# Eleven tables of a DLRM tower selected by matmul for every sample, and the steps around them re-ordered

## The chip, the cores and the metric

The kernel runs on one core of a Trainium2 chip. The metric is the time of one execution on the device, in microseconds (us). The kernel before was timed three times: 109.31 us median, 108.23 to 109.44. Engines: PE (TensorE), DVE (VectorE), ACT (ScalarE), POOL (GpSimd, which issues the gathers) and SP (which issues most other transfers).

## The reference

512 samples, 26 embedding tables of 128-element rows and a bottom output. Twelve tables have 1000 rows. Each sample's 27 vectors (bottom output first) are multiplied with each other, the 351 products above the diagonal and the bottom output go through three layers.

```python
e = jnp.stack([tbl_0[ids[:, 0]], ..., tbl_25[ids[:, 25]]], axis=1)           # 512 x 26 x 128
all_emb = jnp.concatenate([bottom[:, None, :], e], axis=1)                    # 512 x 27 x 128
gram = jnp.einsum('bfd,bgd->bfg', all_emb, all_emb)
z = gram[:, _TRIU_I, _TRIU_J]                                                 # 512 x 351
h = jnp.concatenate([z, bottom], axis=1)
h = jnp.maximum(h @ W_top1 + b_top1, 0.0)                                     # 479 -> 512
h = jnp.maximum(h @ W_top2 + b_top2, 0.0)                                     # 512 -> 256
y = h @ W_top3                                                                # 256 -> 1
```

## The kernel before

The samples are four tiles of 128 (t = 0 to 3). `embT` holds, for every sample, 32 slots of its transposed vectors: slot 0 the bottom output, then the tables that are selected by matmul, then the gathered ones.

**Selected tables ("one-hot", o0 to o10).** SP loads a whole table into `raw` (four buffers; a load waits until DVE has made the low parts of the table four before). PE spreads the ids over partitions (`spread_ids`, L539), ACT writes them to `idb` twice (`less`), DVE compares them with row numbers: four picks a table (L655), each 125 x 1024, into `pick`, of which there is one buffer, so a pick waits until PE has used the pick of the table before. ACT rounds the table to `hi`, DVE subtracts to `lo` (`low_parts`, L660), and PE multiplies both with the picks, 16 matmuls a table (L431, L433), each over 512 samples. ACT moves the result to `embT` (L614). With `FULL = 10`, table 9 is selected in its step o9 for tiles 0 and 1 alone (256 columns), and the step `l0` (`late`) selects tables 9 and 10 for tiles 2 and 3 (32 matmuls of 256 columns). Table 10 of tiles 0 and 1 is gathered.

**Gathered tables.** POOL issues one indirect DMA a table and tile (L386), 62 in all, one about every 1.3 us, into `emb`, four slots to a quad. Tiles 0 and 1 have 16 of them (four quads of four), tiles 2 and 3 have 15. PE transposes a quad (`turn_quad`, L424: q12 is quad 2 of tile 1) once all its gathers have landed and its PSUM bank is free, and DVE or ACT moves it to `embT` (`move_turned`, L614). `r0` turns the bottom output.

**Behind them.** `gram(t)` (L476) makes the products of a tile, 128 matmuls in the trace; it needs every slot of the tile moved, the pad slots 27 to 31 set to zero (`pad`, L673) and the banks it writes moved out. `m` steps (`move_pair`, L628) copy the products to `pairs`, 40 pieces a tile, shared by DVE and ACT; `pairs` must be cleared first (L684). `m00` is the first part of tile 0's copies and `m01` the rest, `CUTS` says where an engine's pieces are cut. The last tile's first pieces (`HEAD = 8`) are copied in halves, the first half as soon as half of gram 3 is done (`move_heads`). `a` steps are the four blocks of layer 1 of a tile (`a20` is block 0 of tile 2), `b` layer 2, `c` layer 3 with DVE's copy to `y` (L732). ReLUs are ACT's; those of tile 2 come in two parts, blocks below `EARLY` at once, the others behind `RELU_AFTER` pieces of tile 3's copies. The q2x quads write banks that hold tile 0's products, so they wait until all of tile 0 has been copied.

Each engine runs its part of one list of steps in order; nothing is scheduled by a program:

```python
ORDER = """
    o0 o1 q00 o2 q01 o3 q02 o4 r0 q03 o5 q10 o6 q11 o7 o8 o9
    q12 q13 g0 m00 l0 m01 g1 m10 q20 q21 m11 q22 a00 a01 a02 q23 a03 g2 m2 b0 q30 a10 a11 a12 a13 q31 c0 b1 q32
    a20 c1 a21 q33 a22 g3 m3 a23 zt b2 zh z1 z2 c2
"""
```

`zt`, `zh`, `z1`, `z2` are the last tile's layers. SP sends the four parts of the layer-1 weights behind the turns of o5, o6, o7 and o8 (`FULL - PAIR_CHUNKS - 1 + c`).

Of the kernel before, what the change touches and what calls it, by code (L numbers as in the profile page):

```python
# [36 lines left out]
FULL = 10  # L37
# [8 lines left out]
EARLY = 3  # L46
# [162 lines left out]
def build(nc, bottom, ids, ids_onehot, tables, w1_pairs, w1_bottom, b1, w2, b2, w3, out):  # L209
    ctx = ExitStack()  # L210
    with ctx:
# [190 lines left out]
        def _(pe):  # L402
# [59 lines left out]
            def gram(t):  # L462
                wait_turns(pe, last_turn(t) if t else turn("onehot", 0, FULL - 1))
                pe.wait_ge(s_pad, t + 1)
# [135 lines left out]
        def move_turned(copy, n, step, t, i, done):  # L600
            src = all_ps[:, BANK[n], :, :]
            if step == "quad":
                slots = quad_slots(t, i)
# [41 lines left out]
        def _(dve):  # L645
            def one_hot(k, first, end):

                dve.wait_ge(s_less, k + 1)
                for c in range(first, end):
# [5 lines left out]
                    nc.vector.tensor_scalar(pick[:, c], idb[:, k % IDBS], rowid[:, c:c + 1], None,  # L655
# [226 lines left out]
```

## Time and profile before

| | |
|---|---|
| median of 3 runs | 109.31 us |
| profiled execution, its own time | 109.74 us |
| its span, first to last instruction | 107.9 us |
| PE busy | 98.6 us (91%) |
| DVE busy | 78.2 us (72%) |
| ACT busy | 70.2 us (65%) |
| POOL busy | 65.1 us (60%) |
| gathers | 62, 1037 ns each |
| chain that ended last | POOL 46%, PE 26%, issue 14%, DVE 8%, DMA 4% |

The page of the profile shows where each engine is busy in 40 slices of the span, 2.7 us each:

```profile
PE   5799999998979979999999979899997999993992
PEld 1338888876768858888999969799995999982991
DVE  6999999997929994999988769804983231886111
ACT  4394699888696979475248769944984204898121
POOL 3777787777778777777777777777776600000000
```

A digit is the busy share of a slice in tenths. The chain is followed back from the last instruction, at each step to what released it. The granted clock of PE is 1.00 over the whole span. A timeline row that ends in brackets tells how long the engine stood before it and for whom; where that engine had long been done, it was another, often a DMA.

### The profile page before, as it was taken

The page shows a single profiled execution, that of the slowest core. Times are in us where ns is not written, and L with a number is a line of the kernel's source. Part 1 is how long each engine was busy: PE and PEld are TensorE (multiplying, and loading weights), DVE is VectorE, ACT ScalarE, POOL GpSimd, SP SyncE. Part 2 cuts the span into 40 slices and gives each one's busy share as a digit, 9 for nine tenths or more (in the row PEclk, how much of TensorE's full clock was granted, in tenths as well). Part 3 has the DMA queues.
Part 4 walks back from the last instruction along what each step waited for, and adds up shares of the span by engine and source line. Part 5 has one row for each costly group of instructions (what it writes and reads, how often), then busy time and mean ns, then how long its engine had stood idle before and what let it go on. Part 6 is the DMA issues. An engine that isn't in the chain of part 4 may idle for free.

```text
span 107.9 us, 2635 instructions
## 1 busy us (share of the span) xinstructions
PE 98.6 (91%) x1031; PEld 83.9 (78%) x1031; DVE 78.2 (72%) x168; ACT 70.2 (65%) x171; POOL 65.1 (60%) x69
## 2 busy tenths in 40 slices
PE   5799999998979979999999979899997999993992
PEld 1338888876768858888999969799995999982991
DVE  6999999997929994999988769804983231886111
ACT  4394699888696979475248769944984204898121
POOL 3777787777778777777777777777776600000000
PEclk9999999999999999999999999999999999999999
DMA  1689999999772865355422228122111110000000
GB/s 29 197 235 235 217 241 231 252 241 237 172 220 59 230 160 146 48 147 137 137 56 70 56 46 246 49 61 70 52 49 49 49 24 6 0 12 0 0 0 1
DMA packets 6087, 12.05 MB, mean 112 GB/s; under 512 B 2040, under 2 KB 3052, under 8 KB 6074
## 3 DMA queue, kind: packets, MB, share of 16 engines
q1 hardware_dynamic: 4068, 7.79, 28.5%
q0 software_dynamic: 1984, 4.07, 15.4%
q8 instruction: 8, 0.13, 0.5%
q14 instruction: 5, 0.04, 0.1%
q10 hardware_dynamic: 22, 0.02, 0.1%
HBM read 11.87 MB, written 0.00 MB: 110 GB/s over the span
## 4 chain that ended last, share of the span: by engine, by line
POOL 46%; PE 26%; issue 14%; DVE 8%; DMA 4%
POOL emb L386 46%; PE all_ps L489 10%; DVE pairs L628 6%; PE all_ps L476 5%; PE all_ps L517 4%; DMA emb<-in_tbl,idx 2%; PE all_ps L485 2%; PE all_ps L424 2%; DMA idx<-in_ids 2%; PE all_ps L588 2%; PE all_ps L524 1%; DVE embT L614 1%; PE all_ps L595 0%; DVE y L744 0%; DVE y L732 0%
## 5 line engine op out<-in xcount | busy, mean ns | idle before, releaser
L386 POOL DMA_INDIRECT emb<-in_tbl,idx x62 | 64.3, 1037 | 20.2 <-issue 18.6
L431 PE MATMUL all_ps<-pick,hi 125*128 125x512 f32 (+1 forms) x96 | 34.8, 371 | 0.1
L433 PE MATMUL all_ps<-pick,lo 125*128 125x512 f32 (+1 forms) x96 | 34.0, 364 | 0.0
L655 DVE TENSOR_SCALAR pick<-idb,rowid 125x1024 fp32r<-125x1024 f32 x40 | 28.6, 760 | 4.4 <-PE all_ps L433 4.4
L628 DVE COPY pairs<-all_ps 27x128 f32<-27x128 f32 (+10 forms) x86 | 23.0, 267 | 10.7 <-PE all_ps L476 8.0
L628 ACT COPY pairs<-all_ps 27x128 f32<-27x128 f32 (+9 forms) x90 | 22.2, 247 | 9.8 <-PE all_ps L476 7.7
L614 ACT COPY embT<-all_ps 128x512 f32<-128x512 f32 (+1 forms) x20 | 17.6, 936 | 7.1 <-PE all_ps L433 6.6
L431 PEld LDWEIGHTS all_ps<-pick,hi 125*128 125x128 f32 x96 | 18.1, 188 | 4.0 <-issue 0.8
L433 PEld LDWEIGHTS all_ps<-pick,lo 125*128 125x128 f32 x96 | 18.1, 189 | 2.8
L489 PE MATMUL all_ps<-pairs,w1p 128*128 128x128 f32 x128 | 16.4, 275 | 0.0
L489 PEld LDWEIGHTS all_ps<-pairs,w1p 128*128 128x128 f32 x128 | 15.3, 192 | 0.0
L476 PE MATMUL all_ps<-embT 128*59 128x54 f32 x512 | 14.7, 218 | 0.0
L476 PEld LDWEIGHTS all_ps<-embT 128*59 128x59 f32 x512 | 14.2, 134 | 0.5 <-ACT embT L614 0.2
L769 ACT CAST hi<-raw 125x1024 fp32r<-125x1024 f32 (+1 forms) x13 | 12.0, 929 | 3.1 <-DMA raw<-in_tbl 3.1
L660 DVE TENSOR_TENSOR lo<-raw,hi 125x1024 fp32r<-125x1024 f32 (+1 forms) x13 | 13.6, 1048 | 0.0
L424 PE MATMUL all_ps<-ident,emb 128*128 128x128 f32 x62 | 9.3, 276 | 2.8 <-DMA emb<-in_tbl,idx 2.2
L424 PEld LDWEIGHTS all_ps<-ident,emb 128*128 128x128 f32 x62 | 7.0, 141 | 4.7 <-issue 3.3
L614 DVE COPY embT<-all_ps 128x512 f32<-128x512 f32 (+1 forms) x7 | 4.6, 663 | 4.8 <-PE all_ps L424 4.8
L485 PE MATMUL all_ps<-botT,w1b 128*128 128x128 f32 x32 | 6.3, 285 | 1.8 <-DVE pairs L628 1.8
L758 ACT COPY idb<-all_ps 125x512 f32<-125x512 f32 x11 | 6.8, 614 | 1.7 <-PE all_ps L539 1.7
L759 ACT ACTIVATE idb<-all_ps 125x512 f32<-125x512 f32 x11 | 6.9, 627 | 0.0
L517 PE MATMUL all_ps<-h,w2s 128*128 128x128 f32 x48 | 6.1, 281 | 0.8 <-DVE y L732 0.6
(41 smaller groups left out, 53.1 us busy)
## 6 DMA issues: line engine op xcount, KB each, us to landing
raw<-in_tbl SPq DMA_DIRECT2D x10, 448.0 KB
w1p<-in_w_pairs SPq DMA_DIRECT2D x4, 256.0 KB
emb<-in_tbl,idx POOLq DMA_INDIRECT x62, 3.5
raw<-in_tbl SPq DMA_DIRECT2D x10, 52.0 KB
w2s<-in_w SPq DMA_DIRECT2D x1, 512.0 KB
raw<-in_tbl SPq DMA_DIRECT2D x2, 224.0 KB
bot<-in_bottom SPq DMA_DIRECT2D x1, 256.0 KB, 9.4
w1b<-in_w_bottom SPq DMA_DIRECT2D x1, 256.0 KB
```

The lines of the kernel that those rows point to most:

```text
L386: pool.indirect_dma_start(emb[:, t % 2, slot - FIRST_GATHERED, :], None, tables[f], bass.IndirectOffsetOnAxis(ap=idx[:, t, f:f + 1], axis= ...
L424: last = nc.tensor.transpose(all_ps[:, BANK[n], k, :], emb[:, t % 2, slot - FIRST_GATHERED, :], ident[:])
L431: nc.tensor.matmul(acc, hi[:, k % SPLITS, chunk, :], pick[:, c, half, first:end], start=(c + half == 0), stop=False)
L433: last = nc.tensor.matmul(acc, lo[:, k % SPLITS, chunk, :], pick[:, c, half, first:end], start=False, stop=(chunk == CHUNKS - 1))
L476: last = nc.tensor.matmul(product_banks(t)[left * SLOT:left * SLOT + PAIR_ROWS, m // IN_BANK, at:at + PAIR * NF], two.rearrange("p b s -> ...
L489: last = nc.tensor.matmul(acc, w1p[:, c, n * P:(n + 1) * P], pairs[:, c, t * P:(t + 1) * P], start=False, stop=(c == PAIR_CHUNKS - 1))
L517: last = nc.tensor.matmul(h2_ps[:, n, :], w2s[:, k, n * P:(n + 1) * P], h1[:, t % 2, k, :], start=(k == 0), stop=(k == N1 - 1))
L614: copy(dst, src).then_inc(done, 1)
L628: copy(dst.rearrange("p g (k m) -> p g k m", k=BANKS)[:, :, banks], src.rearrange("p k m g -> p g k m")[:, :, banks]).then_inc(done, 1)
L655: nc.vector.tensor_scalar(pick[:, c], idb[:, k % IDBS], rowid[:, c:c + 1], None, ALU.is_equal).then_inc(s_pick, 1)
L660: nc.vector.tensor_tensor(split_chunks(lo[:, k % SPLITS], k, step), split_chunks(raw[:, k % RAWS], k, step), split_chunks(hi[:, k % SPLITS ...
L769: nc.scalar.copy(split_chunks(hi[:, k % SPLITS], k, step), split_chunks(raw[:, k % RAWS], k, step)).then_inc(s_hi, 1)
```

## The change

- `FULL` goes from 10 to 11: table 9 is selected for all samples in o9, table 10 in a new step o10 for tiles 0 and 1 and in `l0` for tiles 2 and 3 (16 matmuls instead of 32). All tiles now have 15 gathers, 60 in all, and the last quad of every tile has three slots. q12 stands between o8 and o9. Table 10's picks are half as wide, four in o10 and four behind it for `l0`.
- The selectors are written in two parts, two of the four clears of `pairs` and pad 1 stand behind gram 0 in DVE's order, pads 2 and 3 behind gram 1, pad 0 is ACT's at the start.
- q33 is transposed to two banks and moved by DVE (two slots) and ACT (one slot, `s_lastquad`).
- c0 stands ahead of q31, c1 behind q33, and a22 behind gram 3 with a23; `EARLY` is 2, `RELU_AFTER` 10; three fill matmuls of zeros (`f3`) stand behind b2. `CUTS` gives ACT 8 pieces of tile 0 ahead of the late copy instead of 14.

```diff
-FULL = 10
+FULL = 11
-EARLY = 3
+EARLY = 2
+FILLS = 3
...
-    q12 q13 g0 m00 l0 m01 g1 m10 q20 q21 m11 q22 a00 a01 a02 q23 a03 g2 m2 b0 q30 a10 a11 a12 a13 q31 c0 b1 q32
-    a20 c1 a21 q33 a22 g3 m3 a23 zt b2 zh z1 z2 c2
+    q13 g0 m00 l0 m01 g1 m10 q20 q21 m11 q22 a00 a01 a02 q23 a03 g2 m2 b0 q30 a10 a11 a12 a13 c0 q31 b1 q32
+    a20 a21 q33 c1 g3 m3 a22 a23 zt b2 f3 zh z1 z2 c2
...
+LAST_QUAD, SPLIT_QUAD, SECOND_BANK = (LAST, QUADS - 1), 2, 5
...
-RELU_AFTER = 6
+RELU_AFTER = 10
 HEAD = 8
-CUTS = {0: (20, 14), 1: (10, 10)}
+HEADED = (3,)
+CUTS = {0: (20, 8), 1: (10, 10)}
...
+                if (t, q) == LAST_QUAD:
+                    wait_emptied(pe, n - 1)
                 for k, slot in enumerate(slots):
-                    last = nc.tensor.transpose(all_ps[:, BANK[n], k, :], emb[:, t % 2, slot - FIRST_GATHERED, :], ident[:])
+                    bank = SECOND_BANK if (t, q) == LAST_QUAD and k >= SPLIT_QUAD else BANK[n]
+                    last = nc.tensor.transpose(all_ps[:, bank, k, :], emb[:, t % 2, slot - FIRST_GATHERED, :], ident[:])
...
-                pe.wait_ge(s_pad, t + 1)
+                if t:
+                    pe.wait_ge(s_pad, t)
+                else:
+                    pe.wait_ge(s_pad0, 1)
+                if t == LAST:
+                    pe.wait_ge(s_lastquad, 1)
...
+            def late_one_hot(k):
                 dve.wait_ge(s_less, k + 1)
-                dve.wait_ge(s_turn, turn("onehot", 0, FULL - 1) + 1)
+                first = LATE_TILES * P
+                if k == FULL:
+                    dve.wait_ge(s_turn, turn("onehot", 0, FULL - 1) + 1)
+                    first = 0
                 for c in range(CHUNKS // 2):
-                    nc.vector.tensor_scalar(pick[:, c, :, 0:LATE_TILES * P], idb[:, k % IDBS, :, LATE_TILES * P:B], rowid[:, c:c + 1],
-                                            None, ALU.is_equal).then_inc(s_pick, 1)
+                    nc.vector.tensor_scalar(pick[:, c, :, first:first + B - LATE_TILES * P], idb[:, k % IDBS, :, LATE_TILES * P:B],
+                                            rowid[:, c:c + 1], None, ALU.is_equal).then_inc(s_pick, 1)
...
+            selectors(0, AHEAD + 1)
...
-            for c in range(PAIR_CHUNKS):
-                nc.vector.memset(pairs[:, c, :], 0.0).then_inc(s_clear, 1)
+            selectors(AHEAD + 1, ONEHOT)
+            clear(0, PAIR_CHUNKS // 2)
...
-                if step == "onehot":
-                    if i == 2:
-                        pad(0)
...
                 if step == "gram" and t == 0:
-                    for later in range(1, TILES):
+                    pad(1)
+                    clear(PAIR_CHUNKS // 2, PAIR_CHUNKS)
+                    dve.wait_ge(s_clear, PAIR_CHUNKS)
+                if step == "gram" and t == 1:
+                    for later in range(2, TILES):
                         pad(later)
-                    dve.wait_ge(s_clear, PAIR_CHUNKS)
...
+            nc.scalar.copy(embT[:, 0:P, NF:SLOT], zeros[:, 0:P].unsqueeze(2).to_broadcast([P, P, SLOT - NF])).then_inc(s_pad0, 1)
...
+                    if step == "quad" and (t, i) == LAST_QUAD:
+                        act.wait_ge(s_turn, n + 1)
+                        move_last_slots(nc.scalar.copy)
```

On DVE, around the copies of tile 0 and tile 1 (`pairs<-all_ps`), the order was before (embT MEMSETs are the pads, line numbers are those of the kernel each row comes from):

```order
L614 COPY embT<-all_ps 128x128x4 [waits s_turn]
L673 MEMSET embT 128x128x5 x3
L628 COPY pairs<-all_ps 27x4x32 [waits s_gram,s_clear]
L628 COPY pairs<-all_ps 27x4x32 x2
...
L628 COPY pairs<-all_ps 8x4x32 [waits s_pairD]
L628 COPY pairs<-all_ps 27x4x32 [waits s_gram]
L628 COPY pairs<-all_ps 27x4x32 x2
```

and is now:

```order
L705 MEMSET embT 128x128x5
L702 MEMSET pairs 128x512 x2
L653 COPY pairs<-all_ps 27x4x32 [waits s_gram,s_clear]
L653 COPY pairs<-all_ps 27x4x32 x2
...
L653 COPY pairs<-all_ps 8x4x32 [waits s_pairD]
L705 MEMSET embT 128x128x5 [waits s_gram]
L705 MEMSET embT 128x128x5
L653 COPY pairs<-all_ps 27x4x32 [waits s_gram]
L653 COPY pairs<-all_ps 27x4x32 x2
```

Pads 2 and 3 moved from ahead of tile 0's copies to behind them, and two clears came in ahead of them. On PE, between gram 2 and gram 3 (L476 and L489 are gram, L485 and L498 the first matmul of a layer-1 block, L424 and L432 a quad, L517 and L530 layer 2, L524 and L537 layer 3), before:

```order
L485 MATMUL all_ps<-botT,w1b 128x128 [waits s_h1,s_pairA,s_pairD]
L489 MATMUL all_ps<-pairs,w1p 128x128 x4
L524 MATMUL all_ps<-h,w3s 1x128 [waits s_h2]
L524 MATMUL all_ps<-h,w3s 1x128
L485 MATMUL all_ps<-botT,w1b 128x128
L489 MATMUL all_ps<-pairs,w1p 128x128 x4
L424 MATMUL all_ps<-ident,emb 128x128 [waits s_gather_3_3,s_turnD]
L424 MATMUL all_ps<-ident,emb 128x128 x3
L485 MATMUL all_ps<-botT,w1b 128x128
L489 MATMUL all_ps<-pairs,w1p 128x128 x4
L476 MATMUL all_ps<-embT 59x54 [waits s_rest,s_pairD,s_pad,s_pairA,s_turnA,s_turnD]
```

and now:

```order
L498 MATMUL all_ps<-botT,w1b 128x128 [waits s_h1,s_pairA,s_pairD]
L502 MATMUL all_ps<-pairs,w1p 128x128 x4
L498 MATMUL all_ps<-botT,w1b 128x128
L502 MATMUL all_ps<-pairs,w1p 128x128 x4
L432 MATMUL all_ps<-ident,emb 128x128 [waits s_turnD,s_gather_3_3]
L432 MATMUL all_ps<-ident,emb 128x128 x2
L537 MATMUL all_ps<-h,w3s 1x128 [waits s_h2]
L537 MATMUL all_ps<-h,w3s 1x128
L489 MATMUL all_ps<-embT 59x54 [waits s_rest,s_lastquad,s_pairD,s_pad,s_pairA,s_turnA,s_turnD]
```

c1 moved behind q33, a22 left the place ahead of the gram, and the gram waits for `s_lastquad`.

On PE, where the last selected step ends and gram 0 begins (L433 and L441 are the last select matmuls, L424 and L432 quads, L476 and L489 the gram), before:

```order
L433 MATMUL all_ps<-pick,lo 128x256
L424 MATMUL all_ps<-ident,emb 128x128 [waits s_gather_1_2,s_turnA]
L424 MATMUL all_ps<-ident,emb 128x128 x3
L424 MATMUL all_ps<-ident,emb 128x128 [waits s_gather_1_3,s_less]
L424 MATMUL all_ps<-ident,emb 128x128 x3
L476 MATMUL all_ps<-embT 59x54 [waits s_pad,s_turnA]
L476 MATMUL all_ps<-embT 59x54 x63
```

and now:

```order
L441 MATMUL all_ps<-pick,lo 128x256
L432 MATMUL all_ps<-ident,emb 128x128 [waits s_gather_1_3,s_less]
L432 MATMUL all_ps<-ident,emb 128x128 x2
L489 MATMUL all_ps<-embT 59x54 [waits s_pad0,s_turnA,s_turnD]
L489 MATMUL all_ps<-embT 59x54 x63
```

One quad of three transposes is left between the last select matmul and gram 0, where two quads of four stood; q12 went ahead of o9.

## Rows read from the trace of the kernel before

**Rows 1.** Chain that ended last, in order of time: start us, us, what

```profile
66.20 2.55 DMA emb<-in_tbl,idx
```

**Rows 2.** Timeline of PE, one-hot stage: start us, us, engine, line, out<-in, count, idle

```profile
24.92 0.63 PE L424 MATMUL all_ps<-ident,emb 128*128 128x128 f32 x4 [0.36 <-DMA emb<-in_tbl,idx]
...
29.07 0.60 PE L411 MATMUL all_ps<-ident,bot 128*128 128x128 f32 x4
30.37 0.63 PE L424 MATMUL all_ps<-ident,emb 128*128 128x128 f32 x4 [0.69 <-ACT embT L614]
...
31.30 0.40 PE L431 MATMUL all_ps<-pick,hi 125*128 125x512 f32 x1
...
35.32 0.48 PE L431 MATMUL all_ps<-pick,hi 125*128 125x512 f32 x1
...
39.86 0.63 PE L424 MATMUL all_ps<-ident,emb 128*128 128x128 f32 x4 [0.61 <-DMA emb<-in_tbl,idx]
...
40.79 0.40 PE L431 MATMUL all_ps<-pick,hi 125*128 125x512 f32 x1
...
48.06 0.28 PE L431 MATMUL all_ps<-pick,hi 125*128 125x256 f32 x1
...
50.51 1.04 PE L424 MATMUL all_ps<-ident,emb 128*128 128x128 f32 x8
51.48 3.71 PE L476 MATMUL all_ps<-embT 128*59 128x54 f32 x128
```

**Rows 3.** Gathers 15 and 23 (L386), one answer each: duration, start, time to landing

```profile
L386 POOL DMA_INDIRECT emb<-in_tbl,idx x1: 946/946/946, 21.9 to 21.9; - x1
...
DMA to landing us min/median/max: 5.8/5.8/5.8
...
L386 POOL DMA_INDIRECT emb<-in_tbl,idx x1: 1527/1527/1527, 33.7 to 33.7; - x1
...
DMA to landing us min/median/max: 5.2/5.2/5.2
```

**Rows 4.** Timeline of PE, from gram 2 to the last layer 1

```profile
70.56 3.68 PE L476 MATMUL all_ps<-embT 128*59 128x54 f32 x128
...
82.58 2.02 PE L517 MATMUL all_ps<-h,w2s 128*128 128x128 f32 x16 [0.61 <-DVE y L732]
...
88.27 0.39 PE L485 MATMUL all_ps<-botT,w1b 128*128 128x128 f32 x2
...
89.48 3.68 PE L476 MATMUL all_ps<-embT 128*59 128x54 f32 x128
...
99.16 0.49 PE L485 MATMUL all_ps<-botT,w1b 128*128 128x128 f32 x2 [1.80 <-DVE pairs L628]
```

**Rows 5.** Timeline of DVE, last picks to q22

```profile
47.70 2.18 DVE L655 TENSOR_SCALAR pick<-idb,rowid 125x1024 fp32r<-125x1024 f32 x3
...
50.93 1.66 DVE L669 TENSOR_SCALAR pick<-idb,rowid 125x512 fp32r<-125x512 f32 x4
...
53.28 1.94 DVE L673 MEMSET embT<- 128x640 f32 x3
55.29 6.18 DVE L628 COPY pairs<-all_ps 27x128 f32<-27x128 f32 x20
62.93 3.08 DVE L628 COPY pairs<-all_ps 27x128 f32<-27x128 f32 x10 [1.46 <-PE all_ps L476]
...
66.51 2.75 DVE L628 COPY pairs<-all_ps 27x128 f32<-27x128 f32 x9
69.28 0.72 DVE L614 COPY embT<-all_ps 128x512 f32<-128x512 f32 x1
```

**Rows 6.** Timeline of ACT: copy of o9, ReLUs of tile 1, last layer-2 ReLUs

```profile
50.71 0.63 ACT L614 COPY embT<-all_ps 128x256 f32<-128x256 f32 x1 [1.32 <-PE all_ps L433]
...
81.05 1.14 ACT L778 ACTIVATE h<-all_ps,b1s 128x128 f32<-128x128 f32 x4 [0.26 <-PE all_ps L489]
...
98.87 0.63 ACT L826 ACTIVATE h<-all_ps,b2s 128x128 f32<-128x128 f32 x2
```

More of the change, by code:

```diff
@@ L118 @@
 ORDER = """
-    o0 o1 q00 o2 q01 o3 q02 o4 r0 q03 o5 q10 o6 q11 o7 o8 o9
-    q12 q13 g0 m00 l0 m01 g1 m10 q20 q21 m11 q22 a00 a01 a02 q23 a03 g2 m2 b0 q30 a10 a11 a12 a13 q31 c0 b1 q32
-    a20 c1 a21 q33 a22 g3 m3 a23 zt b2 zh z1 z2 c2
+    o0 o1 q00 o2 q01 o3 q02 o4 r0 q03 o5 q10 o6 q11 o7 o8 q12 o9 o10
+    q13 g0 m00 l0 m01 g1 m10 q20 q21 m11 q22 a00 a01 a02 q23 a03 g2 m2 b0 q30 a10 a11 a12 a13 c0 q31 b1 q32
+    a20 a21 q33 c1 g3 m3 a22 a23 zt b2 f3 zh z1 z2 c2
 """
@@ L566, in _ @@
                     layer2(t)
+                if step == "fill":
+                    fill(all_ps[:, H1_TAIL_BANK], FILLS)
                 if step == "layer3":
@@ L603, in move_turned @@
                 slots = quad_slots(t, i)
+                if (t, i) == LAST_QUAD:
+                    slots = slots[:SPLIT_QUAD]
                 src = src[:, 0:len(slots), :].rearrange("p s b -> p b s")
@@ L614, in move_turned, with move_last_slots @@
             copy(dst, src).then_inc(done, 1)
+        def move_last_slots(copy):
+            slots = quad_slots(*LAST_QUAD)
+            copy(embT[:, LAST * P:B, slots[SPLIT_QUAD]:slots[-1] + 1],
+                 all_ps[:, SECOND_BANK, SPLIT_QUAD:len(slots), :].rearrange("p s b -> p b s")).then_inc(s_lastquad, 1)
         def move_late(copy):
@@ L648, in one_hot @@
                 dve.wait_ge(s_less, k + 1)
+                left, right = columns(k)
                 for c in range(first, end):
@@ L654, in one_hot @@
                             dve.wait_ge(s_turn, turn("onehot", 0, k - 1) + 1)
-                    nc.vector.tensor_scalar(pick[:, c], idb[:, k % IDBS], rowid[:, c:c + 1], None,
+                    nc.vector.tensor_scalar(pick[:, c, :, left:right], idb[:, k % IDBS, :, left:right], rowid[:, c:c + 1], None,
                                             ALU.is_equal).then_inc(s_pick, 1)
@@ L661, in low_parts, with clear @@
                                         split_chunks(hi[:, k % SPLITS], k, step), ALU.subtract).then_inc(s_lo, 1)
-            def late_one_hot():
-                k = FULL
+            def late_one_hot(k):
                 dve.wait_ge(s_less, k + 1)
-                dve.wait_ge(s_turn, turn("onehot", 0, FULL - 1) + 1)
+                first = LATE_TILES * P
+                if k == FULL:
+                    dve.wait_ge(s_turn, turn("onehot", 0, FULL - 1) + 1)
+                    first = 0
                 for c in range(CHUNKS // 2):
-                    nc.vector.tensor_scalar(pick[:, c, :, 0:LATE_TILES * P], idb[:, k % IDBS, :, LATE_TILES * P:B], rowid[:, c:c + 1],
-                                            None, ALU.is_equal).then_inc(s_pick, 1)
+                    nc.vector.tensor_scalar(pick[:, c, :, first:first + B - LATE_TILES * P], idb[:, k % IDBS, :, LATE_TILES * P:B],
+                                            rowid[:, c:c + 1], None, ALU.is_equal).then_inc(s_pick, 1)
+            def clear(first, end):
+                for c in range(first, end):
+                    nc.vector.memset(pairs[:, c, :], 0.0).then_inc(s_clear, 1)
             def pad(t):
@@ L677, in _, with selectors @@
             dve.wait_ge(s_ident, 1)
-            nc.vector.tensor_copy(sel[:], ident[:, 0:ONEHOT].unsqueeze(2).to_broadcast([P, ONEHOT, TP])).then_inc(s_sel, 1)
+            def selectors(first, end):
+                nc.vector.tensor_copy(sel[:, first:end, :],
+                                      ident[:, first:end].unsqueeze(2).to_broadcast([P, end - first, TP])).then_inc(s_sel, 1)
+            selectors(0, AHEAD + 1)
             dve.wait_ge(s_idrow, 16)
@@ L804, in _ @@
                         act.wait_ge(s_clear, PAIR_CHUNKS)
-                    if t == LAST:
-                        move_heads(act, nc.scalar.copy, SCALAR, s_headA)
+                    if t in HEADED and i == 0:
+                        move_heads(act, nc.scalar.copy, SCALAR, t, s_headA)
                     act.wait_ge(s_gram, t + 1)
                     for k, (s, n) in pieces_of(SCALAR, t, i):
-                        if t == LAST and k == HEAD:
-                            act.wait_ge(s_headA, HEAD)
+                        if t in HEADED and k == HEAD:
+                            act.wait_ge(s_headA, HEAD * (HEADED.index(t) + 1))
                         if t == LAST and k == RELU_AFTER:
```

42 lines of the change are left out of this document (24 added, 18 removed).

## The prediction

> **What bounds the kernel now.** I read the chain of waits first, then the timelines of PE, DVE and ACT along it. The chain follows the gathers issued by POOL until one of them lands at 66.20 + 2.55 = 68.75 us, then PE [rows 1], and in the last stage the copies of DVE, which let PE go at 99.16, after 1.80 us [rows 4]. So there are three stretches, with three different last waits.
>
> In the one-hot stage (8 to 51 us) PE is fed almost without a break: o7 and o8 take 48.06 - 40.79 = 7.27 us, 3.64 us a table. It stands still three times: before q02 at 24.92 (0.36 us), before q03 at 30.37 (0.69) and before q11 at 39.86 (0.61) [rows 2]. The view names a copy of ACT for the one at 30.37, but a quad also waits for its gather; the fifteenth gather, started at 21.9, took 5.8 us to land, so the sixteenth, issued later, is what a quad here can still be waiting for [rows 3].
>
> In the middle (51 to 89 us) the copies of tile 0 start at 55.29 and take 6.18 us, DVE then idles 1.46 us until gram 1 is done, moves tile 1 from 62.93 and turns q22 at 69.28; gram 2 starts at 70.56 [rows 4, 5]. In the tail, gram 3 starts at 89.48 and everything behind it takes 107.9 - 89.48 = 18.42 us [rows 4].
>
> **The change, part by part.** All starts below are in the profiled execution's own time, whose span is 107.9 us.
>
> *Start.* The selectors are cut so that only three of eleven stand ahead of the ids, and two of four clears leave the front. The first picks can come some 0.3 us earlier (an estimate; at most the two clears, about 1 us, at least nothing). I count nothing: q02 still needs the twelfth gather, whose number doesn't change, and PE already waits 0.36 us for it [rows 2]. If that gather moved with the work, this would give 0.3 to 0.7 us.
>
> *One gather fewer in tiles 0 and 1.* Table 10 is now selected for all samples, so q03 needs gather 15 instead of 16 and q11 gather 23 instead of 24. Gather 15 lands at 21.9 + 5.8 = 27.7 [rows 3], before r0 is turned at 29.07. Then q03 follows r0 at once: four transposes 0.37 (what lies between o5's end, 31.30 + 3.64, and o6 at 35.32), three 0.28, the two id matmuls 0.56 (30.37 + 0.37 to 31.30). o5 starts at 29.07 + 0.37 + 0.28 + 0.56 = 30.28 instead of 31.30: **-1.02** [rows 2]. o6 then starts at 34.31 and ends at 38.05.
>
> Here q11 waits for gather 23, which was issued at 33.7 and took 5.2 us, to 38.9 [rows 3]. I take it as landed by 38.05: it fell into a burst of the last table load and the first quarter of the layer weights, and that quarter is now sent one table later (SP waits for o6's turn, not o5's), while the table load itself comes a microsecond sooner with o5. Both ends: landed in time, o7 at 38.05 + 0.93 = 38.98, **-1.81** in all; landed at 38.9 as before, o7 at 39.9, -0.9 in all. For a 64 KB gather the Trainium skill (DMA: Bandwidth & Descriptors, Anatomy of one DMA) gives 2.0 us plus bytes over 436 GB/s, 2.15 us, which would put gather 23 at 35.9 and leave no wait at all. The trace has 5.2 us for it, so that rule is no proof that the wait goes, and neither end above uses it.
>
> *One more full table.* o7 and o8: 46.25. q12 now stands between o8 and o9 (0.45): 46.7. o9 has 512 columns instead of 256: to 50.35. o10 has 256: half of 3.64 with a little for its weight loads, 1.92 (bounds 1.82, and the 2.45 that o9 took from 48.06 to 50.51, where it waited for picks): 52.27 [rows 2]. Does DVE keep up? A table costs it one low part, 1.13 us (47.70 + 2.1 to 50.93), and four picks of 0.70, so 3.9 us against PE's 3.64 [rows 5]. Its pick for o8 can start 1.2 us behind o7's start, at 40.2; tables 8 and 9 are ready at 48.0, the copy of q12 at 48.8, the first pick (0.42) and low part of o10 at 50.3, just ahead of the 50.35 at which PE asks for it. So it hides, with nothing to spare; each 0.1 us that DVE is later is 0.1 us on the path. Gram 0 stood 0.97 us behind o9's end, for ACT's copy of 0.63, and q12 and q13 filled that [rows 2, 6]. The copy is the same length behind o10, only q13 is left to fill, so 0.97 again: gram 0 at 53.24 instead of 51.48, **+1.76**.
>
> *Late part.* It selects one table instead of two, 16 matmuls fewer, about 1.9 us of PE. It gives nothing directly, since DVE's copies and not PE come last behind it, as follows.
>
> *Pads and clears.* pad 1 and two clears run on DVE before gram 0 ends, hidden as the three pads were at 53.28. pads 2 and 3 now stand between the copies of tile 0 and tile 1. Where DVE idled 1.46 us, it no longer idles: copies of tile 0 from 53.24 + 3.81 = 57.05 to 63.27; two pads at 0.65 (three took 1.94) to 64.56; ten pieces 3.01 to 67.57; q20, now four slots, 0.72 to 68.3; nine pieces 2.77 to 71.07; q22 0.72 to 71.8 [rows 5]. Gram 2 waits for that: 71.9 instead of 70.56, **+1.34**. PE is done with a03 at about 69.9 by then and idles 2 us. Behind it: the gather of q23 is two places earlier, 66.25 instead of 68.75, and no longer counts [rows 1].
>
> *Gram 2 to gram 3.* Before: 89.48 - 70.56 = 18.92. Layer 2 of tile 1 started at 82.58, waiting for the y copy behind q31; now c0 stands ahead of q31, and the ReLUs of tile 1 come last: they ended 82.19 - 70.56 = 11.63 behind gram 2, plus 0.11 for a fourth transpose in q30, plus 0.1: 11.85 instead of 12.02 [rows 4, 6]. From there 6.90, less a22, now behind gram 3 (1.21, from 88.27 to 89.48), less one transpose of q33 (0.11): 5.58. The cover of a22 is gone, though: gram 3 now waits for the split copy of q33. ACT does two ReLUs first (0.63) and then one slot, which no row has; between 0.31 (a piece of tile 0 on DVE, 6.18 over 20) and 0.63 (256 columns) [rows 5, 6] I take 0.38. That is 0.3 us more. Gram 3 at 71.9 + 11.85 + 5.58 + 0.3 = 89.65, **+0.17** against 89.48.
>
> *Tail.* a23 and a22 behind gram 3 put two ReLUs among ACT's pieces instead of one, +0.28; ACT was through with its pieces by 98.87, DVE just ahead of 99.16, so ACT now ends level [rows 4, 6]. The three fills lie in the 1.8 us in which PE stood before 99.16; at the pitch of a 512-column matmul (3.64 over 16, 0.23) they fit. If they ran at twice that, 0.5 us too late. I count 0.05.
>
> Sum: 107.9 + 0.17 + 0.05, **108.1 us** of span. The profiled execution's own time is 109.74, 1.84 above its span and 0.4 above the median of 109.31; on the median the same difference gives **109.5 us**.
>
> **Rivals.** *Slower, the gathers come no earlier* (chance 0.33). Place: q11, and q03. If gather 23 lands at 38.9 again, o7 and all that follows in the chain is 0.9 us later: 109.0 of span, 110.4 us. If gather 15 also lands only when 16 did, 1.0 more: 111.4. It decides from about 0.9 us on. For it: every table load stretches the gathers in flight, 5.8 and 5.2 us against 2.55 late in the kernel [rows 1, 3]. Against it: fewer bytes are on the way at 34 to 38 us. The lack of slack of DVE at o10 works in the same direction.
>
> *Faster, the early gains pass q02* (0.20). If the twelfth gather lands 0.7 us sooner, the start-up gain passes through to gram 0, and the chain behind it is rigid: 107.4, 108.8 us. With half an ACT wait less at gram 3 and 0.1 less in o10, 107.1, 108.5 us. For it: the gather's landing, not POOL's issue, sets q02. Against it: the loads ahead of it are the same bytes.
>
> *The middle is not bound by DVE* : if the pads cost nothing (PE-bound gram 2 at 69.9 + 0.1), gram 2 would come at 70.0 and the end at 106.2, 107.6 us. DVE's order leaves no room for it: 0.03, counted in the faster case.
>
> **Numbers.** Likeliest (0.47): the gains at q03 and q11 and between gram 2 and 3 pay for the extra table and the two pads; 109.5, its own range 108.6 to 110.3. Two times in ten outside 108.2 to 111.0. About 1% is what a measurement of this kernel can tell from no change. Faster by over 1% 0.20, within 1% 0.47, slower 0.33.
>
> **What would show it.** Right: no wait before q03 and q11, o10 ending at 52.3 with no wait for picks, gram 0 near 53.2, DVE busy without a break from about 57 to 71.8 with two pads in it, PE idle 2 us before gram 2, gram 3 waiting for ACT's last slot, z1's wait for pairs shrunk to under 0.2 us behind the fills. Wrong: a DMA wait before q11, waits for picks in o10, gram 2 starting as soon as a03 is done, or ACT ending after DVE in tile 3.

## The result, and the profile after

| | before | after |
|---|---|---|
| median of 4 runs each | 109.21 us | 111.22 us (110.78 to 112.16) |
| ratio | | 1.021 [1.012, 1.030] |
| profiled execution, its own time | 109.74 us | 111.34 us |
| its span | 107.9 us | 109.5 us |
| PE busy | 98.6 us | 100.5 us |
| gathers | 62 | 60 |

By the ratio the change costs 2.1%, by the medians 1.8%. The forecast was 109.5 us, a span of 108.1, range 108.2 to 111.0. The profiled span is 1.4 us above the forecast one. The page's slices of PE after, 2.74 us each:

```profile
PE   5999989699999999999899969939999998989992
```

Two holes are new: the 6 in the eighth slice (19 to 22 us), where there was a 9, and the 3 in the 27th (71 to 74 us). The timeline of PE names the first, here up to the first matmul of o5 (L432 is a quad, L439 a select matmul):

```profile
16.08 0.66 PE L432 MATMUL all_ps<-ident,emb 128*128 128x128 f32 x4 [0.27 <-DMA emb<-in_tbl,idx]
21.40 0.66 PE L432 MATMUL all_ps<-ident,emb 128*128 128x128 f32 x4 [1.02 <-DMA emb<-in_tbl,idx]
...
26.32 0.63 PE L432 MATMUL all_ps<-ident,emb 128*128 128x128 f32 x4
...
31.67 0.40 PE L439 MATMUL all_ps<-pick,hi 125*128 125x512 f32 x1
```

q00 waits 0.27 us and q01 1.02 us for their gathers. Before, neither waited; q01 was

```profile
19.84 0.60 PE L424 MATMUL all_ps<-ident,emb 128*128 128x128 f32 x4
```

q02 starts at 26.32 without a wait, 1.40 later than before [rows 2]. q03 has no wait: from q02's start to o5 it is 5.35 us, where it was 31.30 - 24.92 = 6.38, so against this profile of before the forecast -1.02 is there (-1.03), on top of a delay of 1.40 that I had not forecast.

The 8th gather is q01's last. Of it, before and then after, the trace says:

```profile
L386 POOL DMA_INDIRECT emb<-in_tbl,idx x1: 1015/1015/1015, 12.3 to 12.3; - x1
...
DMA to landing us min/median/max: 7.3/7.3/7.3
```

```profile
L391 POOL DMA_INDIRECT emb<-in_tbl,idx x1: 959/959/959, 12.9 to 12.9; - x1
...
DMA to landing us min/median/max: 8.4/8.4/8.4
```

It is issued 0.7 us later and takes 1.1 us more to land. The second to the tenth gather are issued 0.6 to 0.8 us late, the eleventh and twelfth in this profile by under 0.1 us. The delay begins at the first. POOL and DVE at the start, before:

```profile
2.98 1.10 POOL L386 DMA_INDIRECT emb<-in_tbl,idx  x1 [1.59 <-DMA idx<-in_ids]
...
1.59 1.53 DVE L678 CAST sel<-ident 128x1375 fp32r<-128x1375 f32 x1
```

and after:

```profile
2.96 1.71 POOL L391 DMA_INDIRECT emb<-in_tbl,idx  x1 [1.56 <-DMA idx<-in_ids]
4.97 1.14 POOL L391 DMA_INDIRECT emb<-in_tbl,idx  x1 [0.30 <-issue]
...
1.59 0.48 DVE L711 CAST sel<-ident 128x375 fp32r<-128x375 f32 x1
...
3.04 0.66 DVE L711 CAST sel<-ident 128x1000 fp32r<-128x1000 f32 x1
```

The first gather occupies POOL for 1.71 us instead of 1.10. The second selector copy, new here, lies inside it. It is also fast: 1000 elements in 0.66 us, where 375 take 0.48 and 1375 took 1.53.

PE at grams 0, 2 and 3 (L489):

```profile
54.51 3.68 PE L489 MATMUL all_ps<-embT 128*59 128x54 f32 x128 [0.40 <-issue]
...
73.21 3.68 PE L489 MATMUL all_ps<-embT 128*59 128x54 f32 x128 [1.84 <-DVE embT L633]
...
90.98 3.68 PE L489 MATMUL all_ps<-embT 128*59 128x54 f32 x128 [0.40 <-DVE embT L633]
```

and DVE's row between gram 0 and gram 2:

```profile
54.29 0.59 DVE L705 MEMSET embT<- 128x640 f32 x1
54.93 1.02 DVE L702 MEMSET pairs<- 128x512 f32 x2
58.29 6.18 DVE L653 COPY pairs<-all_ps 27x128 f32<-27x128 f32 x20 [2.33 <-PE all_ps L489]
64.67 1.27 DVE L705 MEMSET embT<- 128x640 f32 x2 [0.20 <-issue]
65.97 3.08 DVE L653 COPY pairs<-all_ps 27x128 f32<-27x128 f32 x10
68.98 0.67 DVE L633 COPY embT<-all_ps 128x512 f32<-128x512 f32 x1
69.68 2.75 DVE L653 COPY pairs<-all_ps 27x128 f32<-27x128 f32 x9
72.46 0.69 DVE L633 COPY embT<-all_ps 128x512 f32<-128x512 f32 x1
```

From 58.29 to 73.15 DVE has no gap but the 0.20 us ahead of the pads, gram 2 starts at once behind it, and the two pads are 1.27 us of that row. Against [rows 4]: gram 0 to gram 2 was 19.08 us and is 18.70, gram 2 to gram 3 was 18.92 and is 17.77, the tail was 18.42 and is 109.5 - 90.98 = 18.52.

### The profile page after: what moved, and what is told of

It is laid out like the page before. It is cut to its first block, busy times and chain, and to the rows that moved or that the text cites. A ratio compares the mean times of both kernels' runs of the same rounds, so it can differ in the third digit from the quotient of the medians.

```text
span 109.5 us, 2647 instructions
## 1 busy us (share of the span) xinstructions
PE 100.5 (92%) x1031; PEld 84.7 (77%) x1032; DVE 79.4 (72%) x172; ACT 70.7 (65%) x174; POOL 62.9 (57%) x67
## 4 chain that ended last, share of the span: by engine, by line
PE 54%; DVE 13%; POOL 11%; DMA 9%; issue 6%; ACT 5%; DVEq 0%
PE all_ps L439 11%; PE all_ps L441 11%; POOL emb L391 11%; DVE pairs L653 10%; PE all_ps L489 9%; PE all_ps L502 8%; DMA emb<-in_tbl,idx 7%; PE all_ps L530 6%; PE all_ps L432 3%; ACT pairs L653 3%; PE all_ps L498 2%; DMA idx<-in_ids 2%; PE all_ps L605 2%; ACT h L817 2%; DVE embT L633 1%
## 5 line engine op out<-in xcount | busy, mean ns | idle before, releaser
L391 POOL DMA_INDIRECT emb<-in_tbl,idx x60 | 62.1, 1035 | 19.6 <-issue 17.7
L439 PE MATMUL all_ps<-pick,hi 125*128 125x512 f32 (+1 forms) x96 | 35.9, 380 | 0.2
L441 PE MATMUL all_ps<-pick,lo 125*128 125x512 f32 (+1 forms) x96 | 35.1, 372 | 0.0
L681 DVE TENSOR_SCALAR pick<-idb,rowid 125x1024 fp32r<-125x1024 f32 (+1 forms) x44 | 30.7, 740 | 4.5 <-PE all_ps L441 3.9
L633 ACT COPY embT<-all_ps 128x512 f32<-128x512 f32 (+2 forms) x21 | 16.9, 883 | 8.5 <-PE all_ps L441 8.3
L439 PEld LDWEIGHTS all_ps<-pick,hi 125*128 125x128 f32 x96 | 18.1, 188 | 4.6 <-issue 0.8
L441 PEld LDWEIGHTS all_ps<-pick,lo 125*128 125x128 f32 x96 | 18.1, 189 | 3.0
L489 PE MATMUL all_ps<-embT 128*59 128x54 f32 x512 | 14.7, 218 | 2.6 <-DVE embT L633 2.2
L489 PEld LDWEIGHTS all_ps<-embT 128*59 128x59 f32 x512 | 14.2, 134 | 3.4 <-DVE embT L633 2.7
L432 PE MATMUL all_ps<-ident,emb 128*128 128x128 f32 x60 | 9.1, 277 | 2.4 <-DMA emb<-in_tbl,idx 1.3
L432 PEld LDWEIGHTS all_ps<-ident,emb 128*128 128x128 f32 x60 | 6.8, 141 | 4.5 <-DMA emb<-in_tbl,idx 2.1
L530 PE MATMUL all_ps<-h,w2s 128*128 128x128 f32 x48 | 6.2, 281 | 0.4 <-ACT h L817 0.3
L544 PE MATMUL all_ps<-zeros 128*128 128x512 bf16 x12 | 5.2, 567 | 1.2 <-DVE zeros L707 1.2
```

What stands on the lines that cost most here:

```text
L391: pool.indirect_dma_start(emb[:, t % 2, slot - FIRST_GATHERED, :], None, tables[f], bass.IndirectOffsetOnAxis(ap=idx[:, t, f:f + 1], axis= ...
L432: last = nc.tensor.transpose(all_ps[:, bank, k, :], emb[:, t % 2, slot - FIRST_GATHERED, :], ident[:])
L439: nc.tensor.matmul(acc, hi[:, k % SPLITS, chunk, :], pick[:, c, half, first:end], start=(c + half == 0), stop=False)
L441: last = nc.tensor.matmul(acc, lo[:, k % SPLITS, chunk, :], pick[:, c, half, first:end], start=False, stop=(chunk == CHUNKS - 1))
L489: last = nc.tensor.matmul(product_banks(t)[left * SLOT:left * SLOT + PAIR_ROWS, m // IN_BANK, at:at + PAIR * NF], two.rearrange("p b s -> ...
L530: last = nc.tensor.matmul(h2_ps[:, n, :], w2s[:, k, n * P:(n + 1) * P], h1[:, t % 2, k, :], start=(k == 0), stop=(k == N1 - 1))
```

## The experiments

In each experiment the time is the median, then comes the ratio. Theory A: the miss is q01's wait, made by the front edits through the first gather; the pads cost what I forecast. Theory B: the wait at q01 is chance of one profile, and the loss lies elsewhere. Ratios are to the kernel before, timed again beside each of three groups of runs (109.53, 109.34 and 109.7 us).

**The changed kernel again.**

> The changed kernel once more, unchanged. Theory A (the changed front of the program makes the first gathers and loads land later, so q01 waits): the wait for a gather at q01, 1.02 us in the first profile, is there again within 0.4 us, and with it the span of about 109.5. Theory B (the late gather 8 was chance): the wait is gone in this execution and the span is near 108.4, while the time over several runs would still be some 2% above before for another reason.

112.04 us, ratio 1.023 [1.013, 1.032]; span 108.7. The first gather takes 1.75 us:

```profile
20.43 0.65 PE L432 MATMUL all_ps<-ident,emb 128*128 128x128 f32 x4 [0.82 <-DMA emb<-in_tbl,idx]
```

q01 waits again, and q02 0.28 us at 25.47, so B falls. The size is less certain: here q02 is 0.55 us later than before instead of 1.40, and gram 0 starts at 53.73 instead of 54.51. The profiled execution was the fastest of the four.

**q01 and q02 one table later.**

```diff
-o0 o1 q00 o2 q01 o3 q02 o4 r0 q03
+o0 o1 q00 o2 o3 q01 o4 q02 r0 q03
```

> q01 and q02 are turned one table later (q01 behind o3, q02 behind o4); nothing is left out. Theory A, and any in which the wait at q01 sets the end: no wait for a gather at q01 or q02, gram 0 starts about 1.0 to 1.3 us sooner (53.3 instead of 54.51), the end likewise, span 108.3, 1.0% less than the changed kernel. Rival (PE's place isn't the bound, DVE's picks are): DVE stops PE instead, and less than 0.3 us is gained.

110.19 us, 1.007 [1.002, 1.012]; gram 0 at 53.36. The timeline of PE:

```profile
29.73 0.52 PE L432 MATMUL all_ps<-ident,emb 128*128 128x128 f32 x3 [0.88 <-DMA emb<-in_tbl,idx]
```

q01 and q02 wait no more, some 1.5% come back, and the next quad, q03, is the one that waits.

**The start as it was** (selectors in one copy, four clears in front, pad 0 on DVE).

```diff
-            selectors(0, AHEAD + 1)
+            selectors(0, ONEHOT)
...
-            selectors(AHEAD + 1, ONEHOT)
-            clear(0, PAIR_CHUNKS // 2)
+            clear(0, PAIR_CHUNKS)
```

> The changed kernel with the front of the kernel before: selectors written in one piece, all four clears of pairs up front, pad 0 on DVE behind o2's picks. Theory A: the first gather is issued in 1.1 us instead of 1.71, gather 8 lands near 19.6, the wait at q01 is under 0.3 us, and the span is 0.7 to 1.3 us shorter than the changed kernel's, 108.2 to 108.8. Theory B: nothing but chance changes; the front costs its 0.3 to 0.6 us of later start again and the span is 109.5 or more.

110.56 us, 1.009 [1.005, 1.013]. First gather 1.10 us, no wait at q01, but one at q02:

```profile
25.45 0.63 PE L432 MATMUL all_ps<-ident,emb 128*128 128x128 f32 x4 [0.86 <-DMA emb<-in_tbl,idx]
```

The front edits cost 1.3% by medians (112.04 to 110.56). In the profiles gram 0 starts at 53.67, against 54.51 and 53.73 in the two of the changed kernel, so one pair of profiles does not size it. Even with the old front the kernel is 0.9% slower than before, where I had forecast 0.2%. q02 stands at 25.45, where it stood at 24.92 in the kernel before [rows 2] with the same front; that 0.5 us was not separated from the spread of landings.

**The late pads ahead of tile 0's copies.**

```diff
                     pad(1)
                     clear(PAIR_CHUNKS // 2, PAIR_CHUNKS)
+                    pad(2)
+                    pad(3)
...
-                if step == "gram" and t == 1:
-                    for later in range(2, TILES):
-                        pad(later)
```

> The changed kernel with pads 2 and 3 on DVE right behind pad 1 and the two clears, ahead of the copies of tile 0. DVE stood idle 2.33 us there, the two pads take 1.27. My account of the middle (DVE's unbroken row of work from gram 0 to q22 sets gram 2): gram 2 starts 1.27 us sooner after gram 0 (17.4 instead of 18.70), and the span is 1.2 us shorter, 108.3. Rival (PE or the copies of ACT are right behind): a03 ends at 71.3 and ACT's ReLUs at 72.6, so at most 0.6 to 1.3 of it arrives; below 0.3 us would mean that DVE's row wasn't the bound.

110.42 us, 1.007 [1.001, 1.012]. Gram 0 to gram 2, by the timeline of PE:

```profile
55.07 3.68 PE L489 MATMUL all_ps<-embT 128*59 128x54 f32 x128 [0.40 <-issue]
...
72.32 3.68 PE L489 MATMUL all_ps<-embT 128*59 128x54 f32 x128 [0.71 <-DVE embT L633]
```

17.25 us instead of 18.70: 1.45 back, a little more than the two pads' 1.27, since DVE's 0.20 us of issue ahead of them goes too. In that profile q01 waited 1.64 us and q02 0.82, the longest in the four profiles of the changed kernel's order of quads with the 8-row copy: q01 waited 1.02, 0.82 and 1.64 us with eleven tables and 0.51 with ten.

**The second selector copy in 3 and 5 rows instead of 8.**

```diff
-            selectors(AHEAD + 1, ONEHOT)
+            selectors(AHEAD + 1, 2 * (AHEAD + 1))
+            selectors(2 * (AHEAD + 1), ONEHOT)
```

> The changed kernel with its second selector copy (8 rows of 125, 0.66 us, 1.5 elements a ns) cut in two with odd counts of rows, 3 and 5; nothing else. In all four profiles that have the copy of 8 rows the first gather takes 1.71 to 1.75 us on POOL; where it is missing, 1.10. Theory A1 (that one copy holds POOL's first gather up, and through it every later one): the two pieces run at the slower rate (0.48 and about 0.75), the first gather takes 1.1 us, gathers 4 and 8 are issued 0.6 to 0.7 us sooner, q01 waits under 0.4 us, span about 108.6, 0.6 to 0.9 us less. Rival A2 (the clears or ACT's pad 0 do it): the first gather still takes 1.7 us and the span stays near 109 to 109.5. The rule in the Trainium skill (SBUF — State Buffer, on the shared port pair) that a VectorE copy in a 2-port mode holds GpSimd off for its whole length speaks for A1.

110.31 us, 1.011 [1.007, 1.015]; span 108.5. DVE and POOL:

```profile
3.07 1.24 DVE L711 CAST sel<-ident 128x375 fp32r<-128x375 f32 x2
...
2.97 1.16 POOL L391 DMA_INDIRECT emb<-in_tbl,idx  x1 [1.57 <-DMA idx<-in_ids]
```

The same 1000 elements now take 1.24 us on DVE, twice as long, and the gather beside them 1.16 instead of 1.71. The 8th gather is issued at 12.26, as before; q01 has no wait and q02 waits 0.79. The slower copy makes the kernel faster, by about 1.1% (1.011 against 1.021 and 1.023). Gram 0 starts at 53.53, as with the old front (53.67); with the 8-row copy and the same quads it was 54.51, 53.73 and 55.07.

**Only the split of the selectors, put into the kernel before** (3 and 8 rows).

```diff
+            selectors(0, AHEAD + 1)
...
+            selectors(AHEAD + 1, ONEHOT)
             for c in range(PAIR_CHUNKS):
                 nc.vector.memset(pairs[:, c, :], 0.0).then_inc(s_clear, 1)
```

> The kernel before with one part of the change alone: the selectors in two pieces of 3 and 8 rows, the second behind the ids. Theory A1: the first gather takes 1.7 us instead of 1.10, all later ones are issued 0.6 us later, q02 and q03 and q11 wait that much longer, and although the ids are ready 0.4 us sooner the time is 0.3 to 0.7 us above before (ratio 1.003 to 1.006). Rival (the earlier ids pay): first gather 1.1 us, time 0 to 0.4 us below before.

121.53 us, 1.104 [1.095, 1.113], runs from 115.07 to 122.40 us, all with a granted clock of 0.943 to 0.972: far off what either theory said. POOL, and two stretches, in which PE stood and in which it was back at work (length, busy time of PE, PEld, DVE, ACT and POOL, granted clock, DMA share, GB/s):

```profile
2.97 1.75 POOL L386 DMA_INDIRECT emb<-in_tbl,idx  x1 [1.58 <-DMA idx<-in_ids]
5.03 2.21 POOL L386 DMA_INDIRECT emb<-in_tbl,idx  x1 [0.30 <-issue]
7.54 4.85 POOL L386 DMA_INDIRECT emb<-in_tbl,idx  x1 [0.30 <-issue]
```

```profile
19.00:21.00 2.00, 0.00 (x0) 0.00 (x0) 0.00 (x0) 0.00 (x0) 1.59 (x2) 0.50 1.02 211
...
23.00:25.00 2.00, 2.00 (x6) 1.59 (x5) 0.47 (x1) 2.00 (x4) 1.70 (x2) 0.50 0.56 152
```

The third gather holds POOL for 4.85 us, q00 waits 5.77 us, and PE comes back at half its clock (0.50, the 1.2 GHz level), so some more is lost behind the wait. This profile is of the fastest of the six runs: its span is 5.4 us above the one before, and what the other five runs lose beyond that, 4.6 to 7.3 us, is in no profile.

**The same with odd pieces** (3, 3 and 5 rows in the kernel before).

> The kernel before with the selectors in three pieces of 3, 3 and 5 rows, the first ahead of the ids. It differs from the previous run on the kernel before (pieces of 3 and 8, 10% slower, third gather 4.85 us on POOL) only in the cut of the second piece. Theory A1 (the fast copy of 8 rows starts the hold-up of POOL): first gather about 1.1 us, second and third about 1 us, no long gather, no wait of 5.77 us at q00, ratio 0.998 to 1.004. Rival (any later DVE front that runs into the picks without a gap does it): a gather of over 2 us among the first four is there again and the ratio is 1.02 or more.

Runs from 112.86 to 124.24 us, all with a dropped clock (0.944 to 0.985), so no ratio; the profile is again of the fastest. POOL and DVE:

```profile
2.94 1.17 POOL L386 DMA_INDIRECT emb<-in_tbl,idx  x1 [1.54 <-DMA idx<-in_ids]
...
5.66 5.43 POOL L386 DMA_INDIRECT emb<-in_tbl,idx  x1 [0.30 <-issue]
...
6.37 1.27 DVE L657 TENSOR_SCALAR pick<-idb,rowid 125x1024 fp32r<-125x1024 f32 x2
...
11.84 0.76 DVE L657 TENSOR_SCALAR pick<-idb,rowid 125x1024 fp32r<-125x1024 f32 x1 [0.88 <-PE all_ps L433]
```

The first gather is mended (1.17) and the third is not: it lasts from 5.66 to 11.09, about to where DVE's row of picks has its first gap (10.96). In the previous run it ended at 12.39 with no such gap. So the 8-row copy explains the first gather alone. While POOL is held, two picks take 1.27 us; in the changed kernel, where gathers go through beside them, 1.42. The eight kernels with a split that clear only half of `pairs` in front have no such gather, nor have the three with the selectors in one piece. What starts it stays open.

**Ten tables in the changed kernel.**

```diff
-FULL = 11
+FULL = 10
...
-o7 o8 q12 o9 o10
+o7 o8 q12 o9
```

> The changed kernel with FULL = 10 again (table 9 in halves, table 10 of tiles 0 and 1 gathered, 62 gathers, no o10), all else of the change kept. It prices the extra table. My account: PE saves 3.1 us of selecting ahead of gram 0 but q03 and q11 wait for one gather more (1.0 to 2.0 us, as the gathers are late by the front), so gram 0 starts 1.0 to 2.0 us sooner than 54.5, and gram 2 19 us behind it; span 107.8 to 108.6. Rival (the extra table is free, its gathers had been the wait): span as the changed kernel's, 109 or more.

110.81 us, 1.014 [1.010, 1.019]; span 108.9. The ratio is 0.7 to 0.8% below the changed kernel's, but the intervals overlap, and what the eleventh table costs there stays open. Gram 0 comes 2.46 us sooner than in the first profile of the changed kernel (52.05), gram 3 only 0.53 (90.45), and 0.24 later than in the second (90.21): q11 waits 1.27 for its gather, q13 0.57, q22 0.94, q23 0.42, and q33 0.63 ahead of gram 3.

**Only the edits behind gram 2, put into the kernel before** (c0, c1 and a22 moved, q33 in two banks, fills, `EARLY` 2).

> The kernel before with the edits behind gram 2 alone: c0 ahead of q31, c1 behind q33, a22 behind gram 3, q33 split over two banks and two engines (two slots each here), EARLY 2, RELU_AFTER 10, three fills. My account: from gram 2 to gram 3 17.8 to 18.0 us instead of 18.92, and 18.5 instead of 18.42 behind it, so 0.9 to 1.1 us less, ratio 0.990 to 0.992. Rival (q33's last gather, which lands at 87.4 in the kernel before, comes in as the next wait): q33 would stand at 86.7 + and wait up to 0.7 us, gain 0.3 to 0.6, ratio 0.994 to 0.997.

108.79 us, 0.993 [0.989, 0.998]. PE ahead of gram 3:

```profile
86.70 0.63 PE L430 MATMUL all_ps<-ident,emb 128*128 128x128 f32 x4 [0.62 <-issue]
...
88.07 3.68 PE L484 MATMUL all_ps<-embT 128*59 128x54 f32 x128 [0.21 <-DVE embT L626]
```

Gram 2 to gram 3 takes 18.39 us, against 18.92 before and 17.77 in the changed kernel. With 62 gathers q33 is reached before its last one has landed (issued at 84.09, 2.5 to 2.6 us to landing); the two gathers fewer that the extra table brings are what lets the re-ordering give its full 1.15 us.

This run also shows the start of the kernel before, unchanged, a second time:

```profile
25.14 0.63 PE L430 MATMUL all_ps<-ident,emb 128*128 128x128 f32 x4 [0.49 <-DMA emb<-in_tbl,idx]
...
29.70 0.60 PE L430 MATMUL all_ps<-ident,emb 128*128 128x128 f32 x4
```

q03 still needs gather 16 here, and yet it does not wait: it follows q02 by 4.56 us, where it was 5.45 in the profile of before [rows 2]. Gather 16 took 6.3 us to land instead of 7.0. In the other three profiles with 16 gathers in tile 0 and this order of quads the distance is 4.54 to 4.56 as well. Gram 0 starts at 50.64 instead of 51.48.

**Three repairs together**: odd selector pieces, the quads up to q11 one table later, the late pads ahead.

```diff
-o0 o1 q00 o2 q01 o3 q02 o4 r0 q03 o5 q10 o6 q11 o7 o8 q12 o9 o10
+o0 o1 o2 q00 o3 q01 o4 q02 r0 o5 q03 o6 q10 o7 q11 o8 q12 o9 o10
```

> Three repairs of the changed kernel together: odd selector pieces, every quad of tiles 0 and 1 up to q11 turned one table later, pads 2 and 3 ahead of tile 0's copies. My account, in which the three act in different places on one chain: no wait for a gather before gram 0, gram 0 at 52.4 to 52.9, gram 2 17.25 us behind it, gram 3 17.8 behind that, 18.5 to the end: span 106.0 to 106.5, ratio to before 0.982 to 0.988. Rival (DVE's picks bound the one-hot stage once the gathers don't): PE waits for picks or low parts, gram 0 not before 53.3, span 107 or more.

107.54 us, 0.986 [0.983, 0.988]: faster than both kernels. The grams on PE:

```profile
52.11 3.68 PE L489 MATMUL all_ps<-embT 128*59 128x54 f32 x128 [0.40 <-issue]
...
69.36 3.68 PE L489 MATMUL all_ps<-embT 128*59 128x54 f32 x128 [0.73 <-DVE embT L633]
```

No quad waits for a gather. Gram 0 is 2.40 us sooner than in the first profile of the changed kernel (1.62 than in the second), gram 2 follows 17.25 behind (-1.45), the rest is unchanged (17.77 and 18.47): span 105.6.

**That version with the 8-row copy back.**

> The repaired kernel with the selector copy of 8 rows put back; quads one table later and pads ahead stay. First gather 1.7 us. If the late first gathers cost only through the early quads' waits, most is hidden now: 0 to 0.4 us above the repaired kernel (span 105.6 to 106.0). If they hold up more than that, or one of the next gathers is held for microseconds as in the split on the kernel before, 0.6 us or more.

108.15 us, 0.991 [0.987, 0.994]; first gather 1.75, still no quad waits, gram 0 0.45 later. By the ratios, whose intervals just overlap, the copy costs 0.5% with no wait of a quad at all. ACT shows one way, first with the 8-row copy, then without:

```profile
7.82 0.62 ACT L807 CAST hi<-raw 125x512 fp32r<-125x512 f32 x1 [1.18 <-DMA raw<-in_tbl]
```

```profile
7.13 0.62 ACT L808 CAST hi<-raw 125x512 fp32r<-125x512 f32 x1 [0.46 <-DMA raw<-in_tbl]
```

The table load lands 0.7 us later. In all seven profiles with the 8-row copy this cast starts at 7.22 to 7.86 us, in the seven without it at 6.57 to 7.28. That this load is late because the gathers are was not tried.

**That version with ten tables.**

> The repaired kernel (odd selector pieces, quads one table later, pads 2 and 3 ahead) with ten full tables instead of eleven: the price of the extra table where no gather is waited for early. If the extra table costs what it adds to the chain (3.1 us of PE ahead of gram 0 less what the longer late part takes back), gram 0 comes at 49.5 to 50.5, but gram 1 stands behind 32 late matmuls and the gathers of q20 to q23, two numbers later, land as before (q22 near 64.2, q23 near 68.7): gram 2 near 70.3, above the 69.36 of the eleven-table version, span 106.5 to 107.0. So my account says eleven tables are worth 0.8 us once repaired. Rival (the extra table is a pure loss): span 104.5 to 105.3.

108.98 us, 0.984 [0.979, 0.989]; span 107.0. PE:

```profile
63.70 0.63 PE L432 MATMUL all_ps<-ident,emb 128*128 128x128 f32 x4 [2.05 <-DMA emb<-in_tbl,idx]
...
64.39 1.76 PE L502 MATMUL all_ps<-pairs,w1p 128*128 128x128 f32 x8
```

Gram 0 is at 48.71, 3.4 us sooner, and gram 3 at 88.48, 1.35 later than with eleven tables: q22 waits 2.05 us, and the matmuls behind it run at half clock (1.76 us instead of 1.06). In this profile gathers are the bound with ten tables, and the eleventh is worth 1.4 us (105.6 against 107.0). But PE's clock dropped in it, as in four of the six runs (0.984). The two runs at full clock took 107.30 and 107.69 us, level with the 107.42 to 107.94 of eleven tables. So the gain of the eleventh shows only against runs with a dropped clock; that it keeps the clock up is suggested by this and not tested.

## Why the prediction was wrong

- **Start: "I count nothing: q02 still needs the twelfth gather, whose number doesn't change". This step failed.** The number doesn't change, but what comes ahead of it does. I looked only at what the split does for DVE's picks and not at what it puts beside POOL's first gather. That gather takes 1.71 us instead of 1.10, the nine behind it are issued 0.6 to 0.8 us later, and the wait appears ahead of the quad that I watched: q01, 1.02 us, and q00, 0.27. q02 comes at 26.32 instead of 24.92, **+1.40**, as much as the miss of the span; in the second profile it is +0.55 and the span 0.6 us above the forecast. By medians the old front takes 1.5 us back. I had also called the earlier start a gain at worst zero ("at least nothing"); no side of the bound allowed a loss.
- **q03: the -1.02 was mis-sized.** Against the profile that I forecast from it measured -1.03, but that is luck of the pair. The wait of 0.69 us that one gather fewer was to remove is in no other profile with 16 gathers in tile 0. Against the run with the same start the way from q02 to q03 is 4.55 us in the changed kernel and was 4.56, so what is left of the term is about the transpose saved, 0.1 us. An estimate from this: without the other 0.9 us the forecast would have been a span of 109.0 and 110.4 us, near the 110.56 measured with the old front. No run tests that sum.
- q11: its gather landed in 2.6 us, not 5.2, no wait, and I took the right end of the two.
- o5 to gram 0: forecast 22.96, measured 54.51 - 31.67 = 22.84; o10 had no wait for picks.
- Gram 0 to gram 2, with the pads in DVE's row: forecast 18.66, measured 18.70; PE idle 1.84 where I had 2.
- Gram 2 to gram 3: forecast 17.75 (its terms add up to 17.73), measured 17.77; the unseen one-slot copy of ACT took 0.39 against the 0.38 taken.
- Tail: forecast 18.47, measured 18.52; the fills did not pile up (PE has no wait behind them).

So the terms behind o5 are good to 0.12 us. In the first pair of profiles the balance of all terms is what I forecast, +0.2 us, and with +1.4 it is 1.6, the difference of the two spans. But starts vary: gram 0 came at 51.48 and 50.64 with one start and at 54.51, 53.73 and 55.07 with the other, so that pair says little of how the 2.0 us of the medians divide. My slower rival had the right size (110.4 to 111.4) and kind of cause, gathers that land late, but the wrong place, q11 and q03. The faster rival had the wrong sign at q02.

## What to carry to other kernels

An edit that only shortens or splits an idle engine's work must be laid beside what the other engines do in the same microseconds: here a faster copy on DVE cost POOL 0.6 us and the kernel about 1.1%. Where a chain of evenly issued gathers feeds a row of consumers, price a shift of its first member at every consumer, not only at the one that already waits, and keep a table's work between them as slack. Before a wait of one profile is booked as a gain, see whether a second profile of the same code has it: the 0.69 us at q03 were not there. Work that is free in an engine's idle stretch (two pads of 1.27 us) is on the path when put behind it.

## What was not expected of the hardware

- A copy of 8 rows of 125 on DVE took 0.66 us and held a gather's issue on POOL 0.6 us; 3 and 5 rows took 1.24 together, beside the gather too, without holding it. 11 rows took 1.53, but met the gather for only 0.14 us. This agrees with the Trainium skill (VectorE: DVE Perf Modes, Mode 2×_2P), by which the fast two-port form wants an outermost dimension that is even, or odd and equal for source and destination, as far as 8 rows were fast and 3, 5 and 11 slow; that the odd ones do not count as equal is not shown by itself. It agrees with the Trainium skill (SBUF — State Buffer, Who interferes with whom) too, by which DVE in that form and GpSimd lock each other out for a whole instruction: 0.66 us of copy, 0.6 us of hold.
- One gather can hold POOL 4.85 or 5.43 us beside an unbroken row of DVE, over four times its 1.04 us. The kernel before has such a row too and does not show it; these runs don't explain why.
- PE's granted clock fell to 0.50 while it stood 5.77 us, and was 0.50 from 65 to 67 us behind a wait of 2.05 us. Behind waits of 1.02, 1.64 and 1.84 us it stayed at 1.00, but in the kernel before with odd pieces, behind a wait of 1.87 us that ended at 8.35, it was 0.61 on the mean of 9 to 13 us. The length of the wait alone does not tell which.
- Times to landing vary with the execution: the eighth gather took 7.3 us before and 8.4, 7.2 and 8.1 in three profiles with the late start. The 23rd, issued at 33.6, landed in 2.6 us, where 5.2 stood before. That the landing depends on which table load it meets is what I take from this, and wasn't tried.
